# Stage 1 of a fused decoder layer written out in a fixed order for each engine

**Profiler page.** One profiled execution on the slowest core, in us unless ns is written; L12 is line 12 of the kernel. 1 busy time (PEld: TensorE's weight loads), 2 busy tenths in 40 slices (PEclk: granted clock), 3 DMA queues, 4 the chain that ended last, 5 costly groups with the idle time before them and its releaser, 6 DMA issues.

```text
span 308.7 us, 5846 instructions
## 1 busy us (share of the span) xinstructions
PE 244.8 (79%) x1464; PEld 187.7 (61%) x1464; DVE 199.5 (65%) x823; ACT 152.9 (50%) x429; POOL 154.3 (50%) x227
## 2 busy tenths in 40 slices
PE   1087577997727800987999999999799999999992
PEld 1043355777403400355577777666499999999992
DVE  0469999885049998796849872767445555455551
ACT  1457666664276921156656441222165565556551
POOL 7166777656500000013204777756017777778777
PEclk9999999999985965798999999999999999999999
DMA  8999501213220000000001212216334445435431
GB/s 205 312 331 391 200 3 24 53 45 68 64 58 3 0 0 1 0 0 3 1 0 46 78 58 64 87 53 163 91 85 59 54 61 71 61 56 69 45 29 10
DMA packets 35664, 23.16 MB, mean 75 GB/s; under 512 B 8384, under 2 KB 32960, under 8 KB 35520
## 3 DMA queue, kind: packets, MB, share of 16 engines
q1 hardware_dynamic: 27720, 18.15, 20.9%
q0 software_dynamic: 6496, 4.24, 10.0%
q10 hardware_dynamic: 1416, 0.40, 0.6%
HBM read 14.53 MB, written 8.50 MB: 75 GB/s over the span
## 4 chain that ended last, share of the span: by engine, by line
PE 42%; POOL 7%; issue 6%; DVE 2%; ACT 1%; POOLq 0%; DVEq 0%; ACTq 0%
PE bank L856 7%; PE bank L868 7%; PE bank L870 6%; POOL out L1159 6%; PE bank L1090 5%; PE bank L765 3%; PE bank L766 3%; PE bank L767 3%; PE bank L1100 3%; PE bank L775 2%; PE bank L720 2%; PE bank L754 1%; PE bank L1061 1%; POOL rstds L173 1%; ACT pay L747 0%
## 5 line engine op out<-in xcount | busy, mean ns | idle before, releaser
L1159 POOL DMA_INDIRECT out<-loan,xs x38 | 58.8, 1548 | 34.4 <-issue 17.7
L173 POOL TENSOR_TENSOR rstds<-ve,half 128x4 f32<-128x4 f32 x24 | 27.7, 1153 | 45.9 <-DVE ve L171 43.1
L847 POOL DMA_INDIRECT routed<-pay,pos_i x32 | 31.6, 987 | 13.4 <-issue 5.5
L872 ACT ACTIVATE loan<-bank 128x512 f32<-128x512 f32 (+1 forms) x24 | 14.2, 592 | 37.9 <-PE bank L868 24.3
L1090 PE MATMUL bank<-w_sb,h_ffn 128*128 (+1 forms) x228 | 31.8, 275 | 1.4 <-ACT h_ffn L1128 1.4
L1143 DVE TENSOR_TENSOR loan<-bank,loan 128x352 f32<-128x352 f32 x38 | 20.0, 525 | 17.3 <-ACT loan L1117 17.2
L1090 PEld LDWEIGHTS bank<-w_sb,h_ffn 128*128 128x128 f32 (+1 forms) x228 | 28.4, 191 | 2.6 <-issue 1.9
L765 PE MATMUL bank<-w_hi,xs_hi 128*128 x76 | 27.7, 365 | 0.7 <-DVE xs_lo L1134 0.7
L1107 ACT CAST xs_hi<-bank 128x128 fp32r<-128x128 f32 x38 | 10.0, 267 | 34.0 <-PE bank L1090 28.5
L868 PE MATMUL bank<-xT,w_sh 128*128 128x512 f32 (+1 forms) x48 | 26.0, 625 | 0.0
L856 PEld LDWEIGHTS bank<-w_sb,h_ffn 128*128 128x128 f32 (+1 forms) x192 | 22.6, 191 | 5.1 <-issue 2.4
(11 more groups left out here) (220 smaller groups left out, 630.0 us busy)
## 6 DMA issues: line engine op xcount, KB each, us to landing
xs<-routed SPq DMA_DIRECT2D x38, 65.0 KB, 2.0
w_sb<-in_w SPq DMA_DIRECT2D x7, 352.0 KB, 7.9
xr<-in_x SPq DMA_DIRECT2D x8, 256.0 KB, 5.8
cn<-in_ctx SPq DMA_DIRECT2D x8, 256.0 KB, 6.2
cT<-in_ctxT SPq DMA_DIRECT2D x8, 256.0 KB, 6.1
out<-xr SPq DMA_DIRECT2D x8, 256.0 KB, 2.4
w_sb<-in_w SPq DMA_DIRECT2D x8, 192.0 KB, 9.6
dist<-d SPq DMA_DIRECT2D x7, 128.0 KB, 2.0
```

What stands on the lines that cost most here:

```text
L173: return pool_done(pool.tensor_tensor(rstds[:, k, s], ve[:, k, s], half[:, s], ALU.pow))
L847: pool.indirect_dma_start(routed, bass.IndirectOffsetOnAxis(ap=pos_i[:, n:n + 1], axis=0), pay[:, n, :], None, bounds_check=TABLE - 1).the ...
L1159: pool.indirect_dma_start(out_rows, bass.IndirectOffsetOnAxis(ap=xs[:, s % XB, ROW - 1:ROW].bitcast(U32), axis=0), y[:, s % 4, :], None, b ...
```

**Starting point.**

| | before |
|---|---|
| median of 3 runs (lowest to highest) | 310.11 us (309.27 to 310.12) |
| profiled execution, its own time | 310.04 us |
| its span in the trace | 308.7 us |
| busy of the span: PE, DVE, ACT, POOL | 79%, 65%, 50%, 50% |
| granted TensorE clock, mean | 0.949 |
| stage 1 in the trace | 0 to 88.5 us (first square root at 88.52) |

**Reference program.**

```python
x = x + attn(layernorm(x))                 # x + out inside as well
x = x + align(ctx, layernorm(x))           # dynamic time warping
x = x + ffn(layernorm(x))                  # one of 7 experts per token, and a shared one

def attn(x):
    gv = x @ W_in.T + b_in
    gate, val = sigmoid(gv[..., :D]), gv[..., D:]
    sv = tanh(val @ W_s.T + b_s)
    h = linear_scan(a=1 - gate, b=gate * sv)        # h[t] = a[t] h[t-1] + b[t]
    return x + h @ W_o.T + b_o

def align_one(small, large):                        # for each of the 64 sequences
    D = sqrt(max(aa[:, None] + bb[None, :] - 2 * small @ large.T, 0))
    R = dtw_cost(D); path = backtrack(R)            # stage 2
    return sum of small along the path
```

**Patch.** The generator gives way to one function a step (`stats_in`, `normed_in`, `gates_of`, `squash`, `squares`, `scan_states`, `project`, `joined`, `state_normed`, `state_turned`, `product`, `evict`), with the same instructions in each, and the order is written out. In round `c` chunk `c` is scanned, while statistics are taken of chunk `c + 4` and rows normalised of chunk `c + 3`. The context squares move to the round of the scan, the eviction of a distance product to the round after the product. The bias preparation moves behind the first chunk's sigmoid and tanh on ACT, and behind the second chunk's rows on DVE. Ten warming matmuls follow the weight fold on PE. `x` is loaded ahead of `ctx` by two more chunks. In the last chunk all four rows of a tile group are normalised on DVE (two by ACT before), the product goes to two banks, and each half is evicted and sent on its own. The load of the routing bias moves from ACT's queue to SP's, behind the square roots.

```diff
-            for c in range(NC + 3):
+            for c in range(1, NC + 4):
...
                 if 0 <= c - 3 < NC:
                     k = c - 3
+                    cn_in[k] = load(sp, cn[:, k * CT:(k + 1) * CT, :], ...)
+                if 0 <= c - 4 < NC:
+                    k = c - 4
                     cT_in[k] = load(sp, cT[:, k * CW:(k + 1) * CW], ...)
...
+            after(pe, m_warm)
+            for _ in range(10):
+                pe_done(pe.matmul(AB[:, :], warm[:, 0:P], warm[:, :], start=True, stop=True))
...
+            def state_normed(c):
+
+                b = c % 2
+                own = 2 if c < NC - 1 else CT
...
+            def evict(c):
+
+                b = c % 2
+                after(act, need("ABp", c))
+                if c >= 2:
+                    act.wait_ge(s_dist[b], c // 2 * 16)
+                for q in range(2):
+                    r = slice(q * T, (q + 1) * T)
+                    m = mark("d2", c, act_done(act.activation(d2[r, b, :, :], ..., ACT.Relu)))
+                after(sp, m)
+                sp.dma_start(dist_rows[:, c * CT:(c + 1) * CT, :], d2[:, b, :, :]).then_inc(s_dist[b], 16)
+                if c:
+                    fetch_distances(c - 1)
+
+            def evict_last():
+
+                c, b = NC - 1, (NC - 1) % 2
+                act.wait_ge(s_dist[b], c // 2 * 16)
+                for part in range(2):
+                    two = slice(2 * part, 2 * part + 2)
+                    after(act, need(("ABt", 2 * part + 1), c))
+                    o = (X_T, Z)[part]
+                    for q in range(2):
+                        r = slice(q * T, (q + 1) * T)
+                        m = act_done(act.activation(d2[r, b, two, :], ..., ACT.Relu))
+                        queue = act if q else sp
+                        if q == 0 and part:
+                            fetch_distances(c - 1)
+                        after(queue, m)
+                        for t in range(2 * part, 2 * part + 2):
+                            k = 2 * (c * CT + t) + q
+                            queue.dma_start(near[k:P:Q, :, :], d2[r, b, t, :]).then_inc(s_near, 16)
+
+            stats_in(0)
+            stats_in(1)
+            normed_in(0)
             m = pool_done(pool.memset(one[:, :], 1.0))
...
+            gates_of(0)
+            stats_in(2)
+            normed_in(1)
+            squash(0)
             after(act, m_one, m_bo)
             act_done(act.copy(one_r[:, :], one[:, :]))
             m = act_done(act.copy(bo_hi[:, :], bo[:, :]))
...
+            gates_of(1)
+            squash(1)
+            stats_in(3)
+            normed_in(2)
+            for c in range(NC - 2):
+                gates_of(c + 2)
                 if c >= 2:
+                    evict(c - 2)
+                scan_states(c)
+                project(c)
+                squares(c)
+                if c:
+                    state_normed(c - 1)
+                squash(c + 2)
+                if c:
+                    state_turned(c - 1)
+                if c + 4 < NC:
+                    stats_in(c + 4)
+                if c + 3 < NC:
+                    normed_in(c + 3)
+                if c:
+                    product(c - 1)
+                joined(c)
+            c = NC - 2
+            evict(c - 2)
+            scan_states(c)
+            project(c)
+            squares(c)
+            state_normed(c - 1)
+            state_turned(c - 1)
+            scan_states(c + 1)
+            product(c - 1)
+            joined(c)
+            project(c + 1)
+            evict(c - 1)
+            squares(c + 1)
+            joined(c + 1)
+            state_normed(c)
+            state_turned(c)
+            state_normed(c + 1)
+            state_turned(c + 1)
+            product(c)
+            evict(c)
+            product(c + 1)
+            evict_last()
...
-        m_rb = load(act, rb[:, :], ...)
...
-            after(sp, m_tri)
+            after(sp, m_tri, m_dd[-1])
+            m_rb = load(sp, rb[:, :], ...)
```

More of the change, by code:

```diff
@@ L150, in program @@
         mirror = sb("mirror", [P, 4])
+        m_warm = pool_done(pool.memset(warm[:, :], 1.0))
         pool_done(pool.memset(R[:, 0, :], BIG))
@@ L213, in program @@
             cn_in, cT_in = {}, {}
-            for c in range(NC + 3):
-                if 1 <= c < NC:
+            for c in range(1, NC + 4):
+                if c < NC:
                     x_in.append(load(sp, xr[:, c * CT:(c + 1) * CT, :], rows(x)[:, c * CT:(c + 1) * CT, :], f"x_in{c}"))
-                if 0 <= c - 1 < NC:
-                    k = c - 1
-                    cn_in[k] = load(sp, cn[:, k * CT:(k + 1) * CT, :], rows(ctx)[:, k * CT:(k + 1) * CT, :], f"cn_in{k}")
                 if 0 <= c - 3 < NC:
                     k = c - 3
+                    cn_in[k] = load(sp, cn[:, k * CT:(k + 1) * CT, :], rows(ctx)[:, k * CT:(k + 1) * CT, :], f"cn_in{k}")
+                if 0 <= c - 4 < NC:
+                    k = c - 4
                     cT_in[k] = load(sp, cT[:, k * CW:(k + 1) * CW], ctxT[:, k * CW:(k + 1) * CW], f"cT_in{k}")
@@ L225, in program @@
             m_w2 = {e: load(sp, w2_sb[:, e, :, :], w2[:, e, :, :], f"w2_in{e}") for e in range(NE, -1, -1)}
[L227 to L238, removed]
             X_T, Z, SV, OUT, S_T, NORM, AB = bank[0:7]
@@ L286, in mark, with need, span, stats_in @@
                 return m
[L288 to L295, removed]
+            def need(name, c):
+                assert c < 0 or (name, c) in hist, (name, c)
+                return hist.get((name, c))
+            def span(c):
+                return slice(c * CT, (c + 1) * CT)
+            def stats_in(c):
+                mark("rstd", c, ln_stats(0, c, x_in[c]))
+            def normed_in(c):
+                b, s = c % 2, span(c)
+                after(dve, need("rstd", c), need("xnT", c - 2), need("xadd", c - 2))
                 for t in range(CT):
                     m_xn = normalise(0, c * CT + t, xn[:, b, t, :])
-                after(pe, m_xn, m_ident, old("xnT", c - 1))
+                after(pe, m_xn, m_ident, need("xnT", c - 1))
                 for t in range(CT):
@@ L302, in chunk @@
                 mark("xadd", c, pool_done(pool.tensor_tensor(xr[:, s, :], xr[:, s, :], xn[:, b, :, :], ALU.add)))
-                after(act, cn_in[c], old("sq", c - 2))
-                for t in range(CT):
[L305 to L323, removed]
+                after(act, m_t, need("SVp", c - 2))
+                mark("xnT", c, act_done(act.copy(xnT[:, b, :], X_T[:, :])))
+            def gates_of(c):
+                b = c % 2
+                after(pe, need("xnT", c), m_w[0], need("keep", c - 1))
+                mark("Zp", c, pe_done(pe.matmul(Z[:, :], w_g[:, :], xnT[:, b, :], start=True, stop=True)))
+                after(pe, m_fold, need("tanh", c - 1))
+                mark("SVp", c, pe_done(pe.matmul(SV[:, :], w_sv[:, :], xnT[:, b, :], start=True, stop=True)))
@@ new lines, in squash, with squares @@
+            def squash(c):
+                b = c % 2
+                after(act, need("Zp", c), need("scan", c - 2))
+                mark("keep", c, act_done(act.activation(keep[:, b, :], Z[:, :], ACT.Sigmoid, bias=bias[:, 3:4], scale=-1.0)))
+                after(act, need("SVp", c))
+                mark("tanh", c, act_done(act.activation(sv[:, b, :], SV[:, :], ACT.Tanh, bias=bias[:, 5:6], scale=-1.0)))
+            def squares(c):
+                b = c % 2
+                after(act, cn_in[c], need("sq", c - 2))
+                for t in range(CT):
+                    m = act_done(act.activation(sq[:, b, t, :], cn[:, c * CT + t, :], ACT.Square, accum_out=norms[:, c, 1, t:t + 1]))
+                mark("sq", c, m)
@@ L324, in chunk, with scan_states @@
+            def scan_states(c):
+                b = c % 2
+                after(dve, need("keep", c), need("tanh", c))
                 m = dve_done(dve.scalar_tensor_tensor(gv[:, b, :], keep[:, b, :], 1.0, sv[:, b, :], ALU.subtract, ALU.mult))
@@ L326, in chunk, with project, joined @@
                 m = dve_done(dve.memset(keep[:, b, 0:CW:T], 0.0))
-                after(dve, m, old("OUTp", c - 2))
-                m_h = mark("scan", c, dve_done(dve.tensor_tensor_scan(h[:, b, :], keep[:, b, :], gv[:, b, :], 0.0, ALU.mult, ALU.add)))
-                after(pe, m_bo2, old("x1", c - 1))
+                after(dve, m, need("OUTp", c - 2))
+                mark("scan", c, dve_done(dve.tensor_tensor_scan(h[:, b, :], keep[:, b, :], gv[:, b, :], 0.0, ALU.mult, ALU.add)))
+            def project(c):
+                b = c % 2
+                after(pe, m_bo2, need("x1", c - 1))
                 pe_done(pe.matmul(OUT[:, :], one_r[:, :], bo_2[:, None, :].to_broadcast([P, CT, D]), start=True, stop=False, skip_group_check=True))
-                after(pe, m_h, m_w[5])
+                after(pe, need("scan", c), m_w[5])
                 for t in range(CT):
```

(111 more changed lines are left out.)

**Effect.** Slower: a run takes 0.69% more time than it did.

| | before | after |
|---|---|---|
| median of 22 runs (lowest to highest) | 308.97 us (307.05 to 310.9) | 311.93 us (309.38 to 317.9) |
| ratio of comparable runs | 1 | 1.0069, 95% interval 1.0046 to 1.0092 |
| profiled execution, its own time | 310.04 us | 311.88 us |
| its span in the trace | 308.7 us | 310.6 us |
| busy: PE, DVE, ACT, POOL | 79%, 65%, 50%, 50% | 81%, 64%, 49%, 50% |

The kernel became slower by 0.7%, about 2.1 us. The medians are over all runs; the ratio leaves out those that were disturbed, so it is smaller than the ratio of the medians.

A forecast was written before the change was run, and what follows sets the result against it. The prediction took DVE to bound stage 1 in its middle, with stages 2 and 3 only shifting. Its terms, 3.6 + 1.5 + 0.5 = 5.6 us, took 310.1 to 304.5 us, with a range of 301.0 to 308.5.

The forecast's parts named there:

- the start: Stage 1's beginning: statistics and rows move into DVE's idle wait, so the first scan work comes 3.6 us earlier, about 20.4 us.
- third term: End of stage 1, behind the last rows: from eviction to first square root, a net 0.5 us of 7.94 saved.
- second term: Near the end of stage 1: last two scans come back to back, stalls between them mostly go, an estimated 1.5 us.
- The rival in the prediction: PE and ACT in stage 1's rounds: hand-overs add 1.5 us to each of six, 9 us lost, 313.5 us; slower: 0.10.
- the middle: Stage 1 from 40 to 50 us: DVE-bound, so rounds stay as long as DVE makes them, 6.35 us for the first.

**Why the prediction was wrong.**

The forecast was 5.6 us faster, from three terms: 3.6 us won at the start, 1.5 us where the last two scans come back to back, and 0.5 us behind the last rows. Measured, the kernel is 0.69% slower, about 2.1 us.

**The main cause** is the order written out for the last two chunks. Chunk 6's rows of the second norm stand on DVE behind chunk 7's residual add, and chunk 6's distance product stands on PE behind chunk 7's transposes. So chunk 6's product began at 78.01 us, where the old order had it at 74.90, chunk 7's product had to wait for it, and the first square root came at 92.05 in place of 88.52. With chunk 6's rows, transposes and product put ahead of chunk 7's, and no instruction added or taken away, the square root came at 88.27 us and the kernel took 0.9966 times the time before (0.9921 to 1.0012), against 1.0069 (1.0046 to 1.0092) as the change was made.

**The step that failed** is the end of stage 1, the second and the third term. The forecast took about 2 us off the way from the second scan's work to the first square root; measured were 62.34 us against 58.18 before (88.52 - 30.34), 4.2 us more. They fall into two parts, one for each term.

*The third term, behind the last rows*, was to save 0.5 us. From chunk 7's residual add to the first square root it took 19.68 us in place of 17.02, 2.66 us more (the last rows follow that add by 3.3 us in both). The forecast named chunk 6's product standing ahead of chunk 7's on PE, and did not ask when it could start: it had run beside chunk 7's rows, and now stood, with 3.4 us at half clock, between chunk 7's transposes and chunk 7's product. With chunk 6's work put ahead, this part took 15.76 us. The two halves in which the last distances leave saved little: from chunk 7's product to the first square root 9.59 us in place of 9.95, as ACT spent 2.03 us between its two evictions on issuing two DMAs. Two smaller things were missed: PE's clock was at half speed from 76 to 80 us, and chunk 7's product waited 0.96 us for the eviction of chunk 6, though the two used different banks. With PE's idle stretches filled by matmuls and the order left alone, the traced way from the second scan to the square root was 1.6 us shorter; this is the second cost of the end, smaller than the order's.

*The second term* read: "the last two scans come back to back and the stalls between them mostly go, an estimated 1.5 us". The two scans did come together (their first work at 62.69 and 65.19 us, 2.50 apart in place of 5.33), and DVE was 2.97 us ahead at the second. But the stall ahead of chunk 7's residual add grew from 0.75 us to 3.12, and this add came 0.87 us later than before (72.37 against 71.50). From the second scan's work to it the new order took 42.66 us in place of 41.16: 1.5 us lost where 1.5 were to be won. The estimate followed DVE's queue alone; the projection that the add waits for stands on PE behind chunk 5's product. Neither the new order of the last chunks nor the held clock changed this part (42.64 and 42.65 us), and no run put the projection elsewhere, so its cause is read from the traces and not tested.

**The start** was right in mechanism, and little of it lasted. The first scan work was to come 3.6 us earlier and came 2.56 us earlier (21.43 against 23.99), and in four kernels that start with the same instructions 2.1 to 3.6. By the second scan 0.63 us were left, in those four from 0.5 us ahead to 0.2 behind. The first scan took 2.03 us in place of 1.22, and DVE waited 1.10 us for a projection made while PE ran at half clock (granted 0.50 from 24 to 26 us). With nine matmuls put into PE's idle stretch ahead of this, the second scan's work came at 28.92 us in place of 29.71. In the time of that kernel no gain can be seen, 1.0067 (1.0019 to 1.0115), but the interval is wider than such a gain. With the last chunks reordered and the clock held up there as well, the kernel took 0.9980 (0.9949 to 1.0011) without and 0.9920 (0.9893 to 0.9948) with the nine matmuls.

**The rival in the prediction** was a ring through PE and ACT: a product, its eviction, squares, rows, sigmoid and tanh, copies, and only then the next product, estimated at 6.4 us and feared at 1.5 us more than DVE's round in each of six rounds. The trace shows the ring at 6.90 us. The scans of chunks 1 to 4 followed each other in 6.8 us, with DVE busy for 9.72 of 10, so no cost of the ring can be seen there; these rounds were even shorter than before (7.1 to 7.3 us), which the forecast did not count and which put DVE 1.77 us ahead at chunk 4's scan. But when DVE's work grew lighter, the products stayed 6.5 to 6.9 us apart, where the old order went down to 3.6, and chunk 6's scan came 6.90 us behind chunk 5's in place of 5.41: the 1.5 us came in one round and not in six. Moving the eviction behind ACT's copies left 6.9 us, so how to shorten the ring stays open.

**What to carry to other kernels.**

In an order written out by hand, the last rounds need to be followed on every engine: a chunk's work placed behind a later chunk's, on any queue it passes, delays the end by that later chunk's waits. An estimate of a new order goes from instruction to instruction across queues, asking of each what stands ahead of it on its engine; summing the busiest engine's work told the middle here and missed the way from the second scan to the first square root by 6 us. A lead won at the start has to be followed to the end as well: nine matmuls there were worth 0.6% with the last chunks reordered; whether they are worth anything with the end as written is not shown.

**What the runs showed of the hardware that was not expected.**

**PE's granted clock fell between two busy stretches.** PE was busy for 2.00 us from 70 to 72 us, then for 0.33 of the next 2 us and 0.98 of the 2 after that; the granted clock went from 1.00 to 0.50, from 2.4 to 1.2 GHz, and chunk 6's product was at half speed. With matmuls put into the idle stretches it stayed at 1.00 from 66 to 82 us. The Trainium skill says in "TensorE: Matmul & The Clock Gate", section "What's actually happening", that the default state is throttled and activity releases the throttle; the two traces agree.

**The granted clock's rows at the start can't be read literally.** Ten warming matmuls from 7.60 us on took 4.43 us, and nine of the same in the kernel with matmuls added at the start and at the end took 2.11 us from 19.07 us on, 0.44 and 0.23 us each, and both stretches show a clock of 1.00. The durations have to be read beside it.

**The first scan took 2.03 us in every kernel with the new order, 1.22 us before.** POOL's add of 512 columns ran beside it (21.60 to 23.23 us, 1.63 us in place of 1.27); in later rounds the add does not fall on a scan, and the scan takes 1.23. No run isolated it. The Trainium skill, "SBUF — State Buffer", section "SBUF: two separate sides", says that a VectorE operation with two SBUF inputs and a GpSimd operation that reads SBUF lock each other out of a shared pair of ports; the rows fit that. If `gv` (21.43 to 22.12 us), the add with its 1.27 us and the scan with its 1.22 us had run one behind the other, the scan would have ended at an estimated 24.61 us, and it ended at 24.32.
